# Neighbour max of a graph layer: six gathered slots for every tile, and the rows with longer lists packed into one tile per group

## The diff under test

Each tile now gathers exactly 6 slots and reduces 6 + 8. A row whose list is longer than 6 is given a position within its group by a prefix sum (two small matmuls). The further 10 list entries and the row's own number, in two bf16 parts each, are multiplied by a 0/1 selection matrix, so that all such rows of a group of 512 lie packed in one tile of up to 128 rows. That tile's further neighbours are gathered once a group (4 slots always, up to 10), reduced, and stored to a DRAM tensor at the rows' numbers by an indirect DMA. SyncE loads the group's 512 rows of that tensor back, and VectorE takes the maximum with them. Slots that were not fetched are cleared once a group instead of once a tile. At the start a DRAM tensor of 2 MB is filled with zeros. If a group had more than 128 such rows, the general path that is there for longer lists would be taken.

```diff
+MAIN = 6
+OVER = LIST - MAIN
+FIRSTS = 8
+BASE = 10
 BLANKS = 1024
 RING = 4
 ON_POOL = (1, 4, 7)
 ON_ACT = (0, 2, 3, 5, 6)
-MORE = (9, 10, 11, 12, 13, 14, 16)
+MORE = (11, 12, 13, 14, 16)
...
+        over_sel = rows[:, 0, 0:NT * P // 2].bitcast(BF16).rearrange("p (t s) -> p t s", t=NT)
+        over_rows = rows[:, 1, :].rearrange("p (t f) -> p t f", t=NT)
...
+        over_gath = gath[:, 0, MAIN + FIRSTS:MAIN + FIRSTS + OVER, :]
+        over_max = gath[:, 1, MAIN + FIRSTS, :]
...
@@ SyncE
+            def load_overflow(g):
+                sp.wait_ge(s_over_stored, 16 * (g + 1))
+                sp.dma_start(grp(over_rows, g),
+                             over_dram[ds(g * G * P, G * P), :].rearrange("(t p) f -> p t f", p=P)
+                             ).then_inc(s_over_rows, 16)
+
             with sp.Fori(1, NG) as g:
                 for q in range(G):
                     sp.wait_ge(s_tri, 8 * (g * G + q - G + 1))
                     load_panel(g, q)
+                load_overflow(g - 1)
...
@@ TensorE
+            pe.wait_ge(s_list_idx, ISTEPS_OF_LIST * NG)
+            pe.matmul(bank[0][:, 0:NT], tri[:, :], is_over[:, :], start=True, stop=False)
+            pe.matmul(bank[0][:, 0:NT], ones_bf[:, :], over_before[:, :], start=False, stop=True).then_inc(s_prefix, 1)
...
+            def overflow_records():
+
+                pe.wait_ge(s_sel, 1)
+                for g in range(NG):
+                    for q in range(G):
+                        for k in range(2):
+                            i = pe.matmul(over_ps[:, g * (OVER + 1):(g + 1) * (OVER + 1)], over_sel[:, g * G + q, :],
+                                          rec[:, g * G + q, k, :], start=(q == 0 and k == 0),
+                                          stop=(q == G - 1 and k == 1))
+                i.then_inc(s_rec, 1)
...
             def pool_turn(g, first_group, last):
                 for q in range(3):
                     firsts(g, q, last)
+                    if first_group and q == 0:
+                        overflow_records()
...
@@ ScalarE
-            def clear(g, q):
-
-                t = g * G + q
-                act.wait_ge(s_max, t + 1)
-                act.activation(gath[:, q % 2, BASE:LIST, :].rearrange("p k f -> p (k f)"),
+            def clear(g):
+
+                act.wait_ge(s_over_max, g + 1)
+                act.activation(over_gath[:, BASE - MAIN:, :].rearrange("p k f -> p (k f)"),
                                ones_col[:, 0:1].to_broadcast([P, (LIST - BASE) * F]), ACT.Copy, scale=0.0
-                               ).then_inc(s_gath_used, 1)
+                               ).then_inc(s_over_clear, 1)
 
             def turn(g, peeled, second=False):
                 for q in range(G):
                     firsts(g, q, 0, 2)
-                    if q >= 2:
-                        clear(g, q - 2)
-                    elif not peeled:
-                        clear(0 if second else g - 1, q + 2)
+                    if q == 0 and not peeled:
+                        clear(0 if second else g - 1)
...
@@ GpSimd, while the lists are made
+                recs = grp(rec, g)
+                pool.tensor_copy(recs[:, :, 0, 0:OVER], blank_now[:, :, MAIN:LIST]).then_inc(s_list_idx, 1)
+                pool.wait_ge(s_list_idx, ISTEPS_OF_LIST * g + 6)
+                pool.tensor_tensor(recs[:, :, 1, 0:OVER], blank_now[:, :, MAIN:LIST], recs[:, :, 0, 0:OVER],
+                                   ALU.subtract).then_inc(s_list_idx, 1)
+                pool.tensor_copy(grp(is_over, g), found[:, :, NT + MAIN]).then_inc(s_list_idx, 1)
+                for q in range(1, G):
+                    pool.wait_ge(s_list_idx, ISTEPS_OF_LIST * g + 7 + q)
+                    pool.tensor_tensor(over_before[:, ds(g * G + q, 1)], over_before[:, ds(g * G + q - 1, 1)],
+                                       is_over[:, ds(g * G + q - 1, 1)], ALU.subtract).then_inc(s_list_idx, 1)
+                pool.wait_ge(s_list_idx, ISTEPS_OF_LIST * (g + 1))
...
@@ GpSimd, neighbour-max stage
-                for k in range(BASE):
+                for k in range(MAIN):
                     pool.indirect_dma_start(gath[:, q % 2, k, :], None, feat_dram,
                                             bass.IndirectOffsetOnAxis(idx_now[:, q % 2, k:k + 1], axis=0)
                                             ).then_inc(s_gath[q % 2], 16)
-                longest_list = pool.value_load(control[0:1, ds(t + 1, 1)], min_val=0, max_val=LIST)
+
+            def gather_overflow(k):
+                pool.indirect_dma_start(over_gath[:, k - MAIN, :], None, feat_dram,
+                                        bass.IndirectOffsetOnAxis(over_now[:, k - MAIN:k - MAIN + 1], axis=0)
+                                        ).then_inc(s_over_gath, 16)
+
+            def overflow_gathers(g):
+
+                pool.wait_ge(s_over_idx, 2 + 5)
+                pool.wait_ge(s_over_stored, 16 * g)
+                pool.wait_ge(s_over_clear, g + 1)
+                pool.sem_inc(waited["pool"], 1)
+                pool.tensor_copy(over_now[:, :], over_idx[:, ds(g, 1), :].rearrange("p a k -> p (a k)")
+                                 ).then_inc(s_over_now, 1)
+                pool.wait_ge(s_over_now, g + 1)
+                pool.sem_inc(waited["pool"], 1)
+                for k in range(MAIN, BASE):
+                    gather_overflow(k)
+                longest_list = pool.value_load(control[0:1, ds(g + 1, 1)], min_val=0, max_val=LIST)
                 for k0, k1 in zip((BASE,) + MORE, MORE):
                     with pool.If(longest_list > k0):
                         for k in range(k0, k1):
-                            pool.indirect_dma_start(gath[:, q % 2, k, :], None, feat_dram,
-                                                    bass.IndirectOffsetOnAxis(idx_now[:, q % 2, k:k + 1], axis=0)
-                                                    ).then_inc(s_gath[q % 2], 16)
+                            gather_overflow(k)
+
+            def store_overflow(g):
+
+                pool.wait_ge(s_over_max, g + 1)
+                pool.sem_inc(waited["pool"], 1)
+                pool.indirect_dma_start(over_dram, bass.IndirectOffsetOnAxis(over_now[:, OVER:OVER + 1], axis=0),
+                                        over_max, None).then_inc(s_over_stored, 16)
 
             def turn(g, peeled):
                 for q in range(G):
                     gathers(g, q)
+                    if q == 1:
+                        overflow_gathers(g)
+                store_overflow(g)
...
@@ VectorE, ahead of the stage
+            dve.scalar_tensor_tensor(over_pos[:, :], bank[0][:, 0:NT], 2.0, is_over[:, :], ALU.subtract, ALU.mult
+                                     ).then_inc(s_over, 1)
...
+            dve.scalar_tensor_tensor(over_sel, code_row[:, :].unsqueeze(1).to_broadcast([P, NT, P]), -1.0,
+                                     over_pos[:, :].unsqueeze(2).to_broadcast([P, NT, P]), ALU.mult, ALU.is_equal
+                                     ).then_inc(s_sel, 1)
+
+            def overflow_indices():
+
+                over_ps3 = over_ps.rearrange("p (g k) -> p g k", g=NG)
+                c = Count(2)
+                dve.wait_ge(s_rec, 1)
+                dve.tensor_scalar(over_blank[:, :, :], over_ps3, 0.0, None, ALU.is_equal).then_inc(s_over_idx, 1)
+                dve.wait_ge(s_over_idx, c.up())
+                dve.tensor_tensor(over_blank[:, :, :], over_blank[:, :, :],
+                                  blank[:, 0:OVER + 1].unsqueeze(1).to_broadcast([P, NG, OVER + 1]), ALU.mult
+                                  ).then_inc(s_over_idx, 1)
+                dve.wait_ge(s_over_idx, c.up())
+                dve.tensor_tensor(over_blank[:, :, :], over_ps3, over_blank[:, :, :], ALU.add).then_inc(s_over_idx, 1)
+                dve.wait_ge(s_over_idx, c.up())
+                dve.tensor_scalar(over_blank[:, :, :], over_blank[:, :, :], float(N), None, ALU.add
+                                  ).then_inc(s_over_idx, 1)
+                dve.wait_ge(s_over_idx, c.up())
+                dve.tensor_copy(over_idx[:, :, :], over_blank[:, :, :]).then_inc(s_over_idx, 1)
...
@@ VectorE, the stage
-                gathered = dve.value_load(control[0:1, ds(t + 1 + NT, 1)], min_val=16 * BASE, max_val=16 * LIST * NT)
                 dve.wait_ge(s_fp_used, 8 * (t + 1) + 4)
-                dve.wait_ge(s_gath[q % 2], gathered)
-                dve.tensor_reduce(tmp[:, q, :], gath[:, q % 2, :, :].rearrange("p k f -> p f k"), axis=AX,
-                                  op=ALU.max).then_inc(s_max, 1)
+                dve.wait_ge(s_gath[q % 2], 16 * MAIN * (g * 2 + q // 2 + 1))
+                dve.tensor_reduce(tmp[:, q, :], gath[:, q % 2, 0:MAIN + FIRSTS, :].rearrange("p k f -> p f k"), axis=AX,
+                                  op=ALU.max).then_inc(s_gath_used, 1)
                 if following is not None:
                     stage(*following)
 
+            def overflow_maxima(g):
+
```

(131 more changed lines are left out.)

11 lines of the change are left out of this document (6 added, 5 removed).

## The program it belongs to

```python
h = input @ weight
out = jnp.maximum(adj @ h + bias, 0.0)
# for every row: elementwise maximum of out over the row's neighbours
masked = jnp.where(adj_blk[:, :, None] != 0, out[None, :, :], neg)
return jnp.max(masked, axis=1)
```

## Baseline

| | before |
|---|---|
| time, median of 3 runs | 1877.22 us (1876.6 to 1877.94) |
| the profiled execution's own time | 1883.97 us |
| its span | 1882.3 us |
| TensorE matmul busy | 1611.9 us (86%) |
| VectorE busy | 1364.9 us (73%) |
| ScalarE busy | 735.0 us (39%) |
| GpSimd busy | 622.9 us (33%) |
| indirect DMAs from the pooled features | 336 for 32 tiles |
| reductions over the 24 slots (line 1463) | 383.3 to 830.9 us of the span |

### One profiled run, no edit

One profiled execution on the slowest core, in us unless ns is written; L12 is line 12 of the kernel. 1 busy time (PEld: TensorE's weight loads), 2 busy tenths in 40 slices (PEclk: granted clock), 3 DMA queues, 4 the chain that ended last, 5 costly groups with the idle time before them and its releaser, 6 DMA issues.

```text
span 1882.3 us, 36152 instructions
## 1 busy us (share of the span) xinstructions
PE 1611.9 (86%) x11367; PEld 1068.2 (57%) x11367; DVE 1364.9 (73%) x3357; ACT 735.0 (39%) x1138; POOL 622.9 (33%) x734
## 2 busy tenths in 40 slices
PE   4899999776677777779999899969999999978993
PEld 3677777555555655655665566657844444344552
DVE  5699999877888888874556666723379999954434
ACT  2444444344444444431334222346656555530000
POOL 2311111377776766630000000123300000026775
PEclk9999999888887887789999999979999999999997
DMA  4588788332222222213221322324300000024441
GB/s 146 179 298 301 290 299 296 142 98 88 93 86 78 85 92 78 80 46 123 89 89 56 103 89 89 109 73 129 123 0 6 6 6 6 11 70 140 145 145 48
DMA packets 96505, 208.45 MB, mean 111 GB/s; under 512 B 12608, under 2 KB 59328, under 8 KB 88256
## 3 DMA queue, kind: packets, MB, share of 16 engines
q1 hardware_dynamic: 68784, 170.48, 26.0%
q0 software_dynamic: 14992, 30.96, 5.6%
q10 hardware_dynamic: 12672, 6.29, 1.1%
HBM read 184.09 MB, written 23.59 MB: 110 GB/s over the span
## 4 chain that ended last, share of the span: by engine, by line
PE 41%; DVE 24%; issue 19%; POOL 7%; DMA 3%; ACT 2%; DVEq 1%; SPq 1%; POOLq 0%; ACTq 0%
PE bank L584 16%; PE bank L652 6%; DVE partsA L1763 5%; DVE cand L1346 5%; POOL gath L1203 5%; PE bank L554 4%; PE bank L496 4%; PE bank L719 3%; DVE tmp L1463 3%; DVE gath L1448 2%; PE bank L461 2%; DMA gath<-last_features,idx_now 1%; PE bank L481 1%; PE bank L501 1%; DMA gath<-pool_features,idx_now 1%
## 5 line engine op out<-in xcount | busy, mean ns | idle before, releaser
L584 PE MATMUL bank<-partsB,panel 128*128 128x387 bf16 (+1 forms) x2048 | 353.3, 333 | 28.3 <-DVE agg L1282 13.0
L554 PE MATMUL bank<-partsB,first 128*128 128x128 bf16 x3072 | 265.0, 246 | 128.3 <-DVE gath L1448 102.9
L554 PEld LDWEIGHTS bank<-partsB,first 128*128 128x128 fp8e4 x3072 | 230.5, 112 | 184.3 <-issue 175.3
L584 PEld LDWEIGHTS bank<-partsB,panel 128*128 128x128 fp8e4 x2048 | 202.4, 99 | 174.7 <-issue 26.8
L1148 POOL DMA_INDIRECT gath<-pool_features,idx_now x256 | 245.5, 959 | 106.8 <-issue 77.6
L719 PE MATMUL bank<-wide,partsA 128*128 128x512 f32 x512 | 263.2, 596 | 6.7 <-ACT rows L1006 5.2
L1346 DVE MAX8 cand<-bank 128x8 f32<-128x128 f32 x1024 | 213.0, 279 | 11.1 <-PE bank L501 11.1
L496 PE MATMUL bank<-partsA,panel 128*128 128x387 bf16 x1024 | 212.6, 329 | 3.5 <-DVE cand L1346 2.1
L1448 DVE TENSOR_REDUCE gath<-bank 128x128 f32<-128x512 f32 x256 | 164.5, 682 | 63.2 <-PE bank L554 62.2
L816 ACT ACTIVATE first<-bank 128x512 fp8e4<-128x512 f32 x256 | 150.8, 596 | 148.3 <-PE bank L525 148.0
L786 ACT ACTIVATE panel<-bank 128x1024 fp8e4<-128x1024 bf16 x128 | 130.7, 1023 | 148.5 <-PE bank L481 148.5
(11 more groups left out here) (230 smaller groups left out, 2105.6 us busy)
## 6 DMA issues: line engine op xcount, KB each, us to landing
rows<-in_adj SPq DMA_DIRECT2D x64, 1024.0 KB, 7.5
panel<-adjT_panels SPq DMA_DIRECT2D x128, 512.0 KB, 3.3
adjT_panels<-panel SPq DMA_DIRECT2D x32, 512.0 KB, 3.0
panel<-adjT_panels SPq DMA_DIRECT2D x64, 256.0 KB, 2.8
gath<-pool_features,idx_now POOLq DMA_INDIRECT x336
pool_features<-gsc ACTq DMA_DIRECT2D x8, 256.0 KB, 2.3
last_features<-gsc ACTq DMA_DIRECT2D x8, 256.0 KB, 2.2
gath<-last_features,idx_now POOLq DMA_INDIRECT x128, 2.5
```

What stands on the lines that cost most here:

```text
L554: i = pe.matmul(pool_bank[c % 4][:, b * P:(b + 1) * P], first[:, q % 2, j, :], pparts[:, j, k * FE:k * FE + F], start=(k == 0), stop=(k == 2))
L584: i = pe.matmul(bank[q][:, 0:3 * w], panel[:, q, j, :], of_block if w < FE else parts_of[u][:, j, :], start=(j == 0), stop=(j == NT - 1))
```

## Timing with the edit

New time over old: 0.9494, so faster.

The changed kernel takes 1784.52 us (median of 8 runs, 1779.34 to 1788.25) against 1877.58 us before (8 runs, 1875.81 to 1883.2): ratio 0.9494, 95% interval 0.9477 to 0.9511, 93 us less. The profiled execution took 1780.25 us, its span is 1778.3 us.

A forecast was written before the change was run, and what follows sets the result against it. VectorE and TensorE holding each other up in the neighbour-max stage were taken as the bound; 1877 - 80 (stage) + 7 (once) = 1804 us, with 1806 us predicted, range 1782 to 1846.

The forecast's parts named there:

- 80 us saved in the stage: Neighbour-max stage: a group of four tiles takes 46 to 48 us instead of about 57, 80 us over the stage.
- Reduction of 3.1 us, 9 us less a group: VectorE's reduction ending each tile falls from 24 to 14 slots, 5.35 to 3.1 us, 9 us less per four tiles.
- The packed tile's reduction: Work added on VectorE in each group: a reduction over 10 slots, 2.2 us, beside a join of 0.7 us.
- VectorE needs 42.5 us and with 4 us of remaining idle a group takes 46 to 48 us: Neighbour-max stage, per four tiles: VectorE's work after the change plus remaining idle, against about 57 us before.
- TensorE's stop shrinks from 3.2 to 1.5 us a tile and most falls of the clock vanish: Neighbour-max stage: TensorE waits less for VectorE, so most clock halvings vanish, one a group left behind the normalising block.
- GpSimd "gets close" but does not bind: GpSimd's gathers in the stage: from 42 a group to about 31 with a scatter, 39 us, not the limit.
- The chain of gather, reduce, store, reload and join lying bare: Strongest way to slower: overflow chain exposed in every group, 10 us or more, TensorE's halvings staying; 1887 us; slower 0.05.
- One-off cost of 7 us: Ahead of the stage, once: building a selection over 4,096 elements (4.4 us), small operations and 64 small matmuls, plus 7 us.

## Looking back

### Why the prediction was nearly right, and where it was short

**Direction and size.** The forecast was 1806 us (1782 to 1846); 1784.52 us was measured, 93 us less than before where 71 us were forecast. The forecast was the sum of 1877 us before, 80 us saved in the stage and 7 us spent once, 1804 us, and 2 us for which it gave no reason.

**The main cause, shown.** Before, VectorE set the pace of the neighbour-max stage, with TensorE's lost time on top: each tile ended with a 5.35 us reduction over 24 slots, during which TensorE filled four banks and stood. The change makes this reduction 3.2 us (14 slots) and, with it, takes the number of gathers from 42 to 30 a group (192 + 46 over 8 groups, plus one indirect store a group). From the first to the last of these reductions 442.2 us became 335.2 us; 48.1 us of that is work of VectorE, 58.9 us its waiting. Neither half of the change is enough. With the reduction cut to 14 slots alone the kernel took 1845.61 us: VectorE's waiting for gathered rows rose from 12.9 to 69.0 us, as GpSimd needs 52 us a group for 42 gathers. With six gathers a tile alone it took 1859.82 us. With both, and nothing for the longer lists, it took 1770.96 us; before took 1880.40 us beside these three. From the first to the last reduction the two alone saved 32 and 20 us, together 111 us: once the gathers are out of the way, the shorter reduction is worth 91 us (422.2 to 331.1 us).

**Reduction of 3.1 us, 9 us less a group: right.** 3.20 us were measured, 8.6 us less a group. The packed tile's reduction (forecast 2.2 us, 2.35 measured) and the join (0.7, 0.68) were right as well.

**"VectorE needs 42.5 us and with 4 us of remaining idle a group takes 46 to 48 us": the step that was mis-sized.** A group took 43.3 us, 41.1 us of it busy and 2.1 us idle (318.9 and 16.3 us over 31 tiles). The idle time is the larger miss. The prediction did not work its 4 us out of rows, and the added reduction and join fell largely into it: in the kernel with both halves and nothing for the longer lists VectorE stood for 32.8 us in the stage, in the changed kernel for 16.3 us, so that 24.2 us of added work lengthened the stage by only 4.1 us. The changed kernel also clears less often on ScalarE, and what part of this comes from there was not measured. The sum had charged the added work and, beside it, idle time that this work fills. The busy time was 1.4 us too high, mostly by its start: 48.5 us was read from a window of 58 us, while a group took 57.1 us and held 47.4 us (367.0 of 442.2 us). In all the stage gave 107 us in the profiled executions where the sum had 80; the medians, 93 us apart, show about 11 us less than these two executions.

**TensorE's stop shrinks from 3.2 to 1.5 us a tile and most falls of the clock vanish: right.** The stops that the trace puts down to VectorE fell from 102.9 to 51.8 us, 3.2 to 1.6 us a tile. The forecast left out those put down to ScalarE's casts, 21.4 us before and 14.6 us after. Twelve matmuls took over 1.0 us in 79 of 235 cases before and in 20 of 238 after, and the granted clock in the stage rose from 0.83 to 0.95. That the clock itself costs time was shown by filling the stops with unused matmuls: with six gathers a tile and the reduction still over 24 slots this took 14 us off, the clock going from 0.84 to 0.94. It explains a part of the 50 us by which VectorE's waiting for TensorE fell (62.2 to 12.2 us); most of the waiting, 41.7 of 55.5 us, stayed in that run. The rest is argued, not shown: with four banks TensorE can't work ahead through 5.35 us, and what it doesn't do then it must do while VectorE waits. With the reduction cut to 14 slots alone the waiting for TensorE fell to 41.1 us at a clock of 0.87, which fits, but there VectorE's waits for gathered rows gave TensorE time too.

The Trainium skill ("TensorE: Matmul & The Clock Gate", section "What's actually happening") says that a clock gate sets 1.2 or 2.4 GHz by how busy the array has lately been. This case's rows agree with that in direction: the same twelve matmuls took 1.44 us behind a stop of 4.33 us and 0.85 us behind one of 1.14 us, and the granted clock rose when the stops were filled.

**GpSimd "gets close" but does not bind: right.** It issued about 31 indirect DMAs a group, as forecast, and waited 32.2 us in the stage for VectorE to hand it the next indices. At 42 a group it did bind, as the kernel with only the shorter reduction showed (52.9 us a group).

**The chain of gather, reduce, store, reload and join lying bare: did not happen.** VectorE had no wait of its own in front of the packed tile's reduction or the join.

**One-off cost of 7 us: a little low, and one term was missing.** The first reduction started 9.7 us later. In that are the selection matrix (4.46 us), a wait of 2.6 us for GpSimd's last prefix step (1.0 us at that place before), and an end of the list stage that came 4.35 us later; TensorE's full banks gave some back. The trace puts the later end at one place. While the 2 MB of zeros were being stored (issued at 69.7 us, landed 19.2 us later), TensorE stood for the adjacency, as it nowhere did in the list stage before:

```profile
87.88 1.03 PE L521 MATMUL bank<-identb,rows 128*128 128x128 bf16 x8 [3.36 <-DMA rows<-in_adj]
```

VectorE then stood for 3.51 us. Just ahead of this it was 0.95 us earlier than in the kernel before; some 23 us on, the same steps came 4.2 us later. From 80 to 90 us the core's DMA moved 408 GB/s against 320 before. The prediction's sum had nothing for this store. No run leaves the zeros out, so this rests on the trace alone.

### What to carry to other kernels

When two engines pass a few buffers to and fro, the long operation of one is paid twice: by itself, and by what the other can't do meanwhile and then does late and at a lower clock; time both kinds of waiting before and after, since over half of this gain was waiting. Ask which engine is next behind the one that is relieved: here GpSimd, at 52 of 57 us a group, held back two thirds of the gain until its own work was cut (35 us with the shorter reduction alone, 109 us with fewer gathers too). Handling the rare rows in a packed tile cost 4 us in the stage, as most of its work fell into waits that were there already, and 11 us ahead of it, where nothing hid it. So don't add such work and the idle time that it fills in the same sum, and price what is done once, the filling of a tensor too.

### What the runs showed of the hardware

- Reducing slots that lie 512 bytes apart cost VectorE 5347 ns for 3072 elements a partition, 3204 for 1792 and 2348 for 1280. These three lie on a line of 1.67 ns an element and some 0.2 us an instruction. A pass for the eight largest of 4,096 adjacent elements took 4413 ns, 1.08 ns an element. The Trainium skill ("SBUF — State Buffer", section "Door 1: The DMA port swizzle") says that an access which crosses to a new 16-byte line pays a penalty. These rows don't speak against it, but they don't show it: the faster pass is another operation, and the layout was not varied.
- The same length of stop was followed by either clock: after 2.25 us idle twelve matmuls took 1.35 us, after 2.21 us idle 0.85 us, under eight microseconds later. Of the ten stops of 2.21 to 2.25 us for VectorE in the stage of the changed kernel, five were followed by 0.85 us and five by 1.10 to 1.44 us. Even one of 3.27 us, in the kernel before at 490.3 us, was followed by 0.85 us and no slower bank after it.
- An indirect DMA of 128 rows kept GpSimd busy for 0.95 us (0.98 in the changed kernel) and took 0.30 us of issue when it gathered neighbours; storing the packed maxima took 0.99 us.
- While a store of 2 MB ran beside the loads of the adjacency, one of these came so late that TensorE stood 3.36 us for it. No other load of the list stage showed such a wait, with the store or in the kernel without it.
